# Two grouped-query attention stages with K, V and the output turned another way and a new order of work, all copies of layer 0 on DVE

### What does this kernel compute?

```python
q = X @ Wq.T + bq                 # 32 heads of 8
k = encoder_output @ Wk.T + bk    # 8 groups of 8
v = encoder_output @ Wv.T + bv
scores = einsum('bgrqd,bgkd->bgrqk', q, k) / sqrt(HD)
scores = where(causal_mask, -inf, scores); scores = where(padding_mask, -inf, scores)
w = softmax(scores, axis=-1)
out = einsum('bgrqk,bgkd->bgrqd', w, v)
return out @ Wo.T + bo
```

### What does the change do?

Both attentions get a new order of work. K and V are projected together, transposed, into one 128 x 128 tile (`project_kv`, V in the first 64 rows, K in the last 64), two batches ahead. V is turned by one transpose (`turn_v`) and copied by ACT. K goes to DRAM (`k_rows`) and comes back with each row repeated four times. V of the two halves is laid so that both halves add into one PSUM tile; there is one `copy_o`, `turn_o` and `weigh` per batch instead of two. The mask matmuls are spread between other work, and the output projection comes three batches later. In layer 2 ACT makes two of the eight copies of transposed probabilities and DVE six; in layer 0 DVE makes all eight. In layer 0 the loads for later stages are issued batch by batch instead of all at the start.

```diff
-def load_ahead(core, sp):
+def load_ahead(core, sp, b):
...
+        by_act = () if masked else ((0, 3), (1, 1))
...
         def _(sp):
+            def keep_k(b, u):
+                sp.wait_ge(kv_done, b + 1)
+                sp.dma_start(core.k_rows[bass.ds(b, 1)]..., kvT[u][G * HD:P, :]).then_inc(k_out, 16)
+            def load_k(b, u):
+                sp.wait_ge(k_out, b * 16 + 16)
+                if after(b, 2):
+                    sp.wait_ge(k_spread, b * 2 - 2)
+                for c in range(KC):
+                    rows = core.k_rows[bass.ds(b, 1), c * 32:c * 32 + 32, :].rearrange("a g t -> (a g) t")
+                    sp.dma_start(kT[u][:, c, :], rows.unsqueeze(1).broadcast_to([32, R, P])).then_inc(k_in[u], 16)
+            def turn(b, u):
+                keep_k(b, u)
+                if ahead(b, 2):
+                    load_ctx(b + 2, u)
+                load_k(b, u)
...
         def _(dve):
-            def values(b, u):
...
             def batch(b, u):
+                xn_of(b + 2)
+                find_max(b, 0, 0); find_max(b, 0, 1)
+                take_y(b - 3)
+                find_max(b, 0, 2)
+                weigh(b - 2, u)
+                find_max(b, 0, 3)
+                copy_probT(b - 1, 1, 0); copy_probT(b - 1, 1, 1)
+                add_to_x(b - 3)
+                copy_probT(b - 1, 1, 2)
+                find_max(b, 1, 0)
+                copy_attnT(b - 2)
+                find_max(b, 1, 1)
+                copy_probT(b - 1, 1, 3)
+                find_max(b, 1, 2)
+                copy_probT(b, 0, 0)
+                find_max(b, 1, 3)
+                copy_probT(b, 0, 1); copy_probT(b, 0, 2); copy_probT(b, 0, 3)
...
         def _(act):
             def batch(b, u):
+                exps(b, 0)
+                copy_q(b + 1, 1 - u)
+                copy_v(b, u)
+                copy_probT(b - 1, 1, 1)
+                exps(b, 1)
+                copy_o(b - 1)
+                copy_xnT(b + 2)
+                copy_kv(b + 2, u)
+                copy_probT(b, 0, 3)
...
         def _(pe):
+            def project_kv(b, u):
+                pe.wait_ge(ctx_in[u], (b - u) * 8 + 16)
+                for c in range(KC):
+                    last = pe.matmul(ps_io[:, D:D + P], wkv[:, c, :], ctxT[u][:, c, :], start=(c == 0), stop=(c == KC - 1))
+                last.then_inc(kv_put, 1)
+            def turn_v(b, u):
+                pe.wait_ge(kv_done, min(b + 2, B) if isinstance(b, int) else b + 2)
+                if after(b, 3):
+                    pe.wait_ge(y_read, b - 2)
+                pe.transpose(ps_io[:, 0:P], kvT[u][:, :], core.ident[:, :]).then_inc(v_put, 1)
-            def project_k(b, u):
-            def project_v(b, u):
...
             def weigh_values(b, c, u):
...
-                    last = pe.matmul(ps_o[32 * j:32 * j + 32, :], v_aug[u][:, 4 * c + j, :], probT[4 * c + j][:, :],
-                                     start=True, stop=True)
+                    last = pe.matmul(ps_o[32 * j:32 * j + 32, :], v_aug[u][:, c * P + 32 * j:c * P + 32 * j + 32],
+                                     probT[4 * c + j][:, :], start=(c == 0), stop=(c == KC - 1))
...
             def batch(b, u):
+                scores(b, 0, u)
+                project_out(b - 3)
+                turn_o(b - 2)
+                turn_prob(b - 1, 1, 0); turn_prob(b - 1, 1, 1)
+                masks(b, 1, u, 0)
+                turn_v(b, u)
+                project_q(b + 1)
+                masks(b, 1, u, 1)
+                weigh_values(b - 1, 0, 1 - u)
+                masks(b, 1, u, 2)
+                turn_prob(b - 1, 1, 2)
+                masks(b, 1, u, 3)
+                scores(b, 1, u)
+                turn_attn(b - 2, u)
+                turn_prob(b - 1, 1, 3)
+                turn_prob(b, 0, 0)
+                masks(b + 1, 0, 1 - u, 0)
+                turn_xn(b + 2)
+                project_kv(b + 2, u)
+                turn_prob(b, 0, 1)
+                masks(b + 1, 0, 1 - u, 1)
+                weigh_values(b - 1, 1, 1 - u)
+                masks(b + 1, 0, 1 - u, 2)
+                turn_prob(b, 0, 2); turn_prob(b, 0, 3)
+                masks(b + 1, 0, 1 - u, 3)
```

More of the change, by code:

```diff
@@ L255, in _ @@
             finish_stats(dve, core)
-def load_ahead(core, sp):
[L260 to L264, removed]
+def load_ahead(core, sp, b):
+    if b < 3:
+        for half in range(2):
+            sp.dma_start(core.ffn_raw[b][:, half * FF:half * FF + FF],
+                         core.dram[("l0f_wg", "l0f_wu", "l0f_wd")[b]][:, half * FF:half * FF + FF]).then_inc(core.ffn_in[b], 16)
+    elif b == 3:
+        sp.dma_start(core.had[:, :], core.dram["had"]).then_inc(core.had_in, 16)
+        sp.dma_start(core.skip[:, :], core.dram["skip"].rearrange("(p a) -> p a", a=1)).then_inc(core.conv_in, 16)
+    elif b < 4 + KC:
+        sp.dma_start(core.ctxT[:, b - 4, :, :], core.dram["ctxT"][:, :, b - 4, :].rearrange("b p t -> p b t"))\
           .then_inc(core.conv_in, 16)
-    sp.dma_start(core.taps[:, :, :], core.dram["l1a_taps"]).then_inc(core.conv_in, 16)
-    sp.dma_start(core.skip[:, :], core.dram["skip"].rearrange("(p a) -> p a", a=1)).then_inc(core.conv_in, 16)
+    elif b < 8:
+        part = slice((b - 6) * 8, (b - 6) * 8 + 8)
+        sp.dma_start(core.taps[:, part, :], core.dram["l1a_taps"][:, part, :]).then_inc(core.conv_in, 16)
 def hold_experts(core, name, ctx):
@@ L316, in gqa_attention @@
         probT = [sb(f"probT{s}", [P, W4]) for s in range(8)]
-        o_sb = [sb(f"o_sb{c}", [P, W4]) for c in range(2)]
-        recip = sb("recip", [P, R, 4])
+        o_sb = sb("o_sb", [P, W4])
+        recip = sb("recip", [P, H])
         attn = [sb(f"attn{u}", [P, D]) for u in range(2)]
@@ L338, in gqa_attention, with copies, wait_copied, v_places @@
         block = st.enter_context(nc.Block())
+        by_act = () if masked else ((0, 3), (1, 1))
+        def copies(b, c, j):
+            to = [n for n in itertools.product(range(2), range(4)) if n <= (c, j)]
+            on_act = sum(n in by_act for n in to)
+            return b * (8 - len(by_act)) + len(to) - on_act, b * len(by_act) + on_act
+        def wait_copied(eng, b, c, j):
+            on_dve, on_act = copies(b, c, j)
+            if (c, j) in by_act:
+                eng.wait_ge(t_done_a, on_act)
+            else:
+                eng.wait_ge(t_done_v, on_dve)
+        def v_places(u):
+            return v_aug[u][:, :].rearrange("p (c x) -> p c x", c=KC)[:, :, 0:P].rearrange("p c (j e) -> p c j e", j=4)
         @block.sync
@@ L356, in _ @@
             load_ctx(1, 1)
[L357 to L372, removed]
             if not masked:
+                over_tiles(sp, turn)
                 load_experts(core, sp, "l2f")
+                return
+            for b in range(B):
+                if b == 7:
+                    sp.wait_ge(sum_done, 6)
+                    sp.dma_start(core.w_sums[:, :], core.w_sum[:, :]).then_inc(core.sums_out, 16)
+                turn(b, b % 2)
+                if b == 7:
+                    sp.wait_ge(core.sums_out, 16)
+                    sp.dma_start(core.w_all[:, :, :].rearrange("p q n -> p (q n)"),
+                                 core.w_sums.rearrange("q n -> (q n)").partition_broadcast(P)).then_inc(core.sums_in, 16)
+                load_ahead(core, sp, b)
         @block.gpsimd
@@ L420, in _ @@
                     spread(b, b % 2)
-                    quantise(b)
+                    for step in range(2 * b - 18, 2 * b - 16):
+                        if 0 <= step < 9:
+                            quantise(step)
             else:
@@ L427, in sum_weights @@
             def sum_weights(n, half):
-                if half == 0:
-                    dve.wait_ge(core.ffn_in[n], 16)
+                dve.wait_ge(core.ffn_in[n], 16 * (half + 1))
                 dve.tensor_reduce(core.w_sum[:, 2 * n + half:2 * n + half + 1], core.ffn_raw[n][:, half * FF:half * FF + FF],
@@ L466, in copy_probT, with weigh @@
             def copy_probT(b, c, j):
-                n = b * G + 4 * c + j
-                dve.wait_ge(t_put, n + 1)
+                if (c, j) in by_act:
+                    return
+                dve.wait_ge(t_put, b * G + 4 * c + j + 1)
                 if after(b, 1) and j == 0:
                     dve.wait_ge(pv_put, b * 2 + c - 1)
[L471 to L476, removed]
-                dve.drain()
[L478 to L482, removed]
+                dve.tensor_copy(probT[4 * c + j][:, :], ps_t[j % 2][:, :]).then_inc(t_done_v, 1)
+            def weigh(b, u):
+                dve.wait_ge(r_put, b + 1)
+                o = ps_o[:, :].rearrange("p (h e) -> p h e", h=H)
+                dve.reciprocal(recip[:, :], o[:, :, HD])
+                dve.drain()
+                dve.tensor_tensor(attn[u][:, :].rearrange("p (h d) -> p h d", h=H), o[:, :, 0:HD],
+                                  recip[:, :].unsqueeze(2).broadcast_to([P, H, HD]), ALU.mult).then_inc(attn_done, 1)
             def copy_attnT(b):
```

(212 more changed lines are left out.)

159 lines of the change are left out of this document (61 added, 98 removed).

### What did one profiled run look like?

One profiled execution on the slowest core, in us unless ns is written; L12 is line 12 of the kernel. 1 busy time (PEld: TensorE's weight loads), 2 busy tenths in 40 slices (PEclk: granted clock), 3 DMA queues, 4 the chain that ended last, 5 costly groups with the idle time before them and its releaser, 6 DMA issues. The chain is left out here.

```text
span 1707.8 us, 30199 instructions
## 1 busy us (share of the span) xinstructions
PE 1409.8 (83%) x8343; PEld 893.0 (52%) x8344; DVE 1119.2 (66%) x2588; ACT 776.9 (45%) x2320; POOL 578.6 (34%) x548
## 2 busy tenths in 40 slices
PE   3999997577659978899979999977993699987993
PEld 2555664355534344566456666554661466654662
DVE  3888887688748856423647999865336588864224
ACT  2666664244440026331107777723430588843331
POOL 2113220677747523572011111003436100003661
PEclk9999999689989969999988999988996699998997
DMA  8000000600010022496210000412443000231224
GB/s 262 11 19 7 9 7 1 200 1 0 0 50 0 0 80 71 158 302 222 74 32 11 9 9 9 151 60 59 128 107 92 29 25 25 84 123 56 83 83 160
DMA packets 84521, 119.92 MB, mean 70 GB/s; under 512 B 9693, under 2 KB 64800, under 8 KB 83936
## 3 DMA queue, kind: packets, MB, share of 16 engines
q1 hardware_dynamic: 73840, 90.97, 16.4%
q0 software_dynamic: 10608, 28.07, 5.6%
HBM read 87.54 MB, written 32.38 MB: 70 GB/s over the span
## 5 line engine op out<-in xcount | busy, mean ns | idle before, releaser
L598 ACT ACTIVATE l0a_prob<-l0a_ps_s,l0a_neg_max 128x128 f32<-128x128 f32 x512 | 141.0, 422 | 82.3 <-DVE l0a_neg_max L463 82.3
L598 ACT ACTIVATE l2a_prob<-l2a_ps_s,l2a_neg_max 128x128 f32<-128x128 f32 x512 | 140.9, 424 | 54.9 <-DVE l2a_neg_max L463 54.9
L953 ACT ACTIVATE l3a_prob<-l3a_ps_s,l3a_neg_max 128x256 f32<-128x256 f32 x256 | 104.5, 483 | 31.4 <-DVE l3a_neg_max L876 29.9
L196 POOL TENSOR_TENSOR ln_rstd<-ln_var_eps,minus_half 128x16 f32<-128x16 f32 x8 | 23.4, 2919 | 264.2 <-POOLq L160 238.0
L463 DVE TENSOR_REDUCE l0a_neg_max<-l0a_ps_s 128x4 f32<-128x512 f32 x128 | 81.9, 684 | 32.2 <-PE l0a_ps_s L691 32.2
L398 POOL TENSOR_TENSOR l2a_k_head<-l2a_kT,head_of_row 128x512 f32<-128x512 f32 x32 | 32.6, 1039 | 177.9 <-ACT l2a_kT L579 177.9
L463 DVE TENSOR_REDUCE l2a_neg_max<-l2a_ps_s 128x4 f32<-128x512 f32 x128 | 82.1, 684 | 13.5 <-PE l2a_ps_s L691 13.4
L876 DVE TENSOR_REDUCE l3a_neg_max<-l3a_ps_s 128x2 f32<-128x512 f32 x128 | 84.2, 682 | 8.8 <-PE l3a_ps_s L1004 8.5
L1566 PE MATMUL l1a_ps_y<-l1a_kv,l1a_tap 128*128 128x512 f32 x192 | 84.3, 602 | 3.7 <-POOL l1a_kv L1538 3.7
L471 DVE COPY l0a_probT<-l0a_ps_t 128x512 f32<-128x512 f32 x128 | 82.3, 684 | 4.5 <-PE l0a_ps_t L700 4.4
L471 DVE COPY l2a_probT<-l2a_ps_t 128x512 f32<-128x512 f32 x128 | 82.1, 683 | 4.3 <-PE l2a_ps_t L700 4.3
(11 more groups left out here) (461 smaller groups left out, 3630.1 us busy)
## 6 DMA issues: line engine op xcount, KB each, us to landing
l1f_w_gu<-in_l1f_w_gu SPq DMA_DIRECT2D x32, 352.0 KB, 6.8
expert_results<-zeros SPq DMA_DIRECT2D x1, 8320.0 KB, 27.0
l1f_got<-expert_results SPq DMA_DIRECT2D x16, 512.0 KB, 4.1
expert_results<-l2f_y_sb SPq DMA_DIRECT2D x47, 128.0 KB, 1.7
l1f_w_d<-in_l1f_w_d SPq DMA_DIRECT2D x32, 176.0 KB
l2f_w_gu_all<-in_l2f_w_gu SPq DMA_DIRECT2D x1, 4096.0 KB, 14.1
l3f_w_gu_all<-in_l3f_w_gu SPq DMA_DIRECT2D x1, 4096.0 KB, 13.6
l3f_got<-expert_results SPq DMA_DIRECT2D x16, 256.0 KB, 5.9
```

The costliest lines, as they stand in the source:

```text
L598: last = act.activation(prob[4 * c + j][:, r * P:r * P + P], ps_s[j][:, r * P:r * P + P], ACT.Exp, bias=neg_max[:, j, r:r + 1])
L953: last = act.activation(prob[4 * c + j][:, m * D:m * D + D], ps_s[j][:, m * D:m * D + D], ACT.Exp, bias=neg_max[:, j, m:m + 1])
```

### What were the times without the change?

| | before |
|---|---|
| time, median of 3 runs | 1718.68 us (1714.95 to 1718.85) |
| the profiled execution's own time | 1709.63 us |
| its span | 1707.8 us |
| TensorE clock granted, mean | 0.92 |
| busy: PE | 1409.8 us, 83% |
| busy: PEld | 893.0 us, 52% |
| busy: DVE | 1119.2 us, 66% |
| busy: ACT | 776.9 us, 45% |
| busy: POOL | 578.6 us, 34% |

### Did it help?

The kernel now needs 2.8% less time.

The changed kernel takes 1663.55 us, median of 10 runs (1659.64 to 1674.05), against 1715.04 us for the kernel before (10 runs, 1701.52 to 1722.46). The ratio is 0.9717, with a 95% interval of 0.9684 to 0.9749.

The account below looks back on a forecast made before the run. TensorE was taken to set the pace, with DVE meeting it in layer 0 after the change. 16 x 1.7 + 16 x 1.1 = 45 us gained, less 6 lost, gave -39 us: 1680 us, range 1662 to 1702.

Parts of the forecast that it names:

- TensorE, busy for 14.74 of 15.54 us, sets the pace of layer 0: Layer 0 attention, steady batch: TensorE, working strictly in program order with small waits, sets the pace; DVE is busy 12.88 us.
- The change takes 1.2 us of TensorE work from each batch: Both layers: half the K projection (1.06 us), V turned not projected (0.66), one turn_o fewer (0.66); 1.2 with overlaps.
- another 0.4 us were forecast from the order: Layer 0: TensorE stood idle 0.8 us per batch; the new order fills waits with other work, and half was counted.
- Layer 0 comes to 13.8 us: Layer 0 batch: DVE and TensorE, with DVE's waits and drains, meet near 13.8 us, 1.7 less than before.
- DVE's work was put at 12.4 us: Layer 0 batch: DVE loses V's copy and one reciprocal-and-multiply pair, about 0.5 us, keeping eight copies at 0.64 us each.
- Layer 2 comes to 12.9 us, and ACT has room for two copies: Layer 2 batch: TensorE stays the limit, 1.1 us less than before; ACT, busy 9.87 of 13.50 us, takes two copies.
- The way of K through DRAM costs 6 us at the two starts: First batch of each layer: K's trip through DRAM cannot be hidden, some 3 us each, 6 us lost.
- The rival, K or shared buffers late in every batch: Both layers: TensorE stands still 2 us more in each of 32 batches, giving 1744 us; chance of slower 0.07.
- 45 us gained and 6 lost: Whole kernel: 16 x 1.7 plus 16 x 1.1 us gained in layers 0 and 2, less 6 us at the starts.

### Why was the prediction right, and which of its steps were wrong?

The kernel became faster by 48.6 us in the profiled executions, 1707.8 to 1659.2, where 39 us were forecast. The main cause is the new order of work in the two attention stages, because it makes TensorE's saved work count: with about 1.1 us of TensorE's work per batch put back into layer 0 and 0.8 into layer 2, the new order lost 22.8 us of its gain, while leaving out about as much in the old order took only 4.2 us off. The second cause is ACT's two copies in layer 2: given back to DVE, they cost that stage 14.3 us. If these two losses add, which no run tested, some 11 us are left for the order by itself and DVE's shorter work, nearly all of it in layer 0. The old order was not tried with ACT's two copies.

- *TensorE, busy for 14.74 of 15.54 us, sets the pace of layer 0.* This step failed. With about 1.0 us of TensorE's work per batch left out of the old kernel, its batch went from 15.54 to 15.3 us. In layer 0 the pace was set by a loop of waits: scores, maxima on DVE, exponentials and a copy of K on ACT, a transpose that needs the same PSUM tile as that copy, output projection, next scores. None of what was left out lies between that transpose and the next scores; in front of the transpose TensorE only waited longer, 0.52 us instead of 0.22. With ACT's copy of K made twice in the old kernel (0.52 us more on an engine that was idle for 4.8), a layer 0 batch grew by 0.39 us; in the new order, with ACT's copy of K and V made three times, the steady batch of layer 0 was no longer. The trap was to read 95% busy as a limit. The Trainium skill's page "Perfetto Trace Analysis", section "Identifying the Most-Contended Engine", warns that matmul busy share is a poor measure of how near TensorE is to its limit, because matmuls are pipelined, and names the share of peak arithmetic and the busy share of weight loads as better ones. The trace agrees with the warning: 95% busy, and 1.0 us less work took 0.2 us off. The weight loads alone do not settle it here. They were busy for 60% of the old batch of layer 0 (9.36 of 15.54 us), and for 62% of a changed batch of layer 2 (7.82 of 12.69 us), where 0.8 us more of TensorE's work made the batch 0.65 us longer.
- *The change takes 1.2 us of TensorE work from each batch.* Nearly right: TensorE's busy time fell by 1.5 us in layer 0 (14.74 to 13.27) and by 1.2 in layer 2 (13.45 to 12.28). In layer 0 another 0.4 us were forecast from the order, which fills TensorE's waits. With 1.1 us of the work put back the new order took 15.15 us a batch there, 0.4 under the old one, and without it up to 14.41, some 0.8 less; so the split came close, although the old order would not have given the 0.8.
- *Layer 0 comes to 13.8 us.* It came to between 14.05 and 14.41. DVE's work was put at 12.4 us and was 12.5 to 13.0: the addition to x took between 0.55 and 1.15 us in five successive batches instead of 0.42, because it now meets GpSimd's spreading of K, and the longer it took, the longer the batch. With two of the copies given to ACT in layer 0 too, DVE's work fell to about 11.5 us and the batch only to 14.05, which the kernel with all eight copies on DVE and extra copies of K and V on ACT kept as well. So a chain other than DVE's work holds the 14.05 us; which one was not isolated.
- *Layer 2 comes to 12.9 us, and ACT has room for two copies.* It came to about 12.6. The room was there; the price was missing. With all eight copies on DVE in layer 2 the stage took 226.6 instead of 212.3 us, so the two copies bring 14.3 in the new order (of which some may be the addition to x: without ACT's help it met GpSimd's work in layer 2 too and took 0.84 us in the median instead of 0.42). That TensorE is the limit in layer 2 now, busy for 12.28 of 12.69 us, fits: about 0.8 us more of its work made the batch 0.65 longer. What exactly paced layer 2 in the old order stays open; neither less TensorE work (1.9 us off the stage) nor a longer copy of K (no change) moved it, and DVE was busy for 12.74 of 14.03 us.
- *The way of K through DRAM costs 6 us at the two starts.* Oversized. From the start of GpSimd's reciprocal deviations (of the normalisation) to the first scores it was 16.7 us before and 17.5 after in layer 0, and 11.8 and 12.1 in layer 2: 1.1 us together.
- *The rival, K or shared buffers late in every batch.* It did not come: a load of K landed 2.1 us after its issue, GpSimd waited for it, but over 50 us of steady batches TensorE's scores waited for GpSimd once, for 0.3 us.

The sum was forecast as 45 us gained and 6 lost. The stages, measured from their first scores, gained 48.6; the 1.1 us lost at the starts lie before that, and the rest of the span made up for them. The total was right for partly wrong reasons, and so by some luck: the new order broke a loop that the argument had not seen, layer 0 gained 23.6 us where 27 were forecast, layer 2 25.0 where 18 were, and the starts cost less.

### What carries over to other kernels?

An engine that is 95% busy in a stage need not set its pace. Follow one batch around, from a result back to the same result of the next batch, and ask of each removed piece of work whether it lies on that loop; about the same saving was worth 4 us off the loop and 23 us once the loop was gone. When several engines are near their limit, moving two copies to one that has room can be worth as much as removing work: 14.3 us in one stage here.

### What did the runs show of the hardware that was not expected?

An addition of two SBUF tiles on DVE is slowed when GpSimd multiplies at the same time. The timelines of the changed kernel, layer 0 and then layer 2:

```profile
208.77 2.04 POOL L438 TENSOR_TENSOR l0a_k_head<-l0a_kT,head_of_row 128x512 f32<-128x512 f32 x2 [7.61 <-DMA l0a_kT<-k_rows]
...
210.03 1.06 DVE L521 TENSOR_TENSOR x_rows<-x_rows,l0a_y_sb 128x256 f32 x1 [0.21 <-issue]
...
963.48 0.42 DVE L521 TENSOR_TENSOR x_rows<-x_rows,l2a_y_sb 128x256 f32 x1 [0.19 <-issue]
963.83 2.04 POOL L438 TENSOR_TENSOR l2a_k_head<-l2a_kT,head_of_row 128x512 f32<-128x512 f32 x2 [10.56 <-DMA l2a_kT<-k_rows]
```

Where the addition starts first it takes 0.42 us; where GpSimd's multiplication is running it takes 1.06 (0.55 to 1.18 in the steady batches of this stage). Where both started together, the addition kept its 0.42 us and the two multiplications took 2.32 instead of 2.04:

```profile
950.95 0.42 DVE L521 TENSOR_TENSOR x_rows<-x_rows,l2a_y_sb 128x256 f32 x1 [0.21 <-issue]
950.95 2.32 POOL L438 TENSOR_TENSOR l2a_k_head<-l2a_kT,head_of_row 128x512 f32<-128x512 f32 x2 [10.32 <-DMA l2a_kT<-k_rows]
```

With all copies on DVE in layer 2 the addition came later and met the multiplication there too:

```profile
971.47 2.22 POOL L438 TENSOR_TENSOR l2a_k_head<-l2a_kT,head_of_row 128x512 f32<-128x512 f32 x2 [11.52 <-DMA l2a_kT<-k_rows]
...
971.59 1.20 DVE L521 TENSOR_TENSOR x_rows<-x_rows,l2a_y_sb 128x256 f32 x1 [0.19 <-issue]
```

The Trainium skill's page "SBUF — State Buffer", section "Who interferes with whom", says that a DVE instruction with two SBUF inputs contends with a GpSimd instruction that reads SBUF, and that the one that comes first blocks the other; the traces agree. DVE's copies out of PSUM, beside the same multiplications, stayed at 0.67 to 0.69 us.
